# Window attention: score products in the four 64x64 quarters of the array, with one pair of score banks and a third bank for the second norm

## The diff under test

The block-diagonal queries go. Each window and image has a product of its own: 48 channels by 49 queries, with 294 columns of keys. The image chooses the half of the array's rows (partitions 0 or 64) and the PSUM bank, the window of the duo chooses the half of its columns (output partitions 0 or 64). So a duo's scores lie on 113 partitions in one fixed pair of banks, and one table sum of 588 columns takes them; the next duo's products wait for that sum. Softmax and transposes work on 113 partitions, with gap rows of zeros between. The bank that this frees becomes `ps_m[2]`, for outputs, projection and second norm; `ps_m[1]` keeps queries and the values' first half.

```diff
-    "g2": (PP, 1), "be2": (PP, 1), "rel": (2 * N, HN), "masked": (2 * N, 4 * N),
+    "g2": (PP, 1), "be2": (PP, 1), "rel": (QP, HN), "masked": (QP, 4 * N),
...
-        qbd = [sb(f"qbd{a}", [PP, NWC, 2 * N]) for a in range(2)]
+        q = [sb(f"q{a}", [PP, NWC, N]) for a in range(2)]
...
-        ps_s = [ctx.enter_context(nc.psum_tensor(f"ps_s{i}", [128, 512], F32)) for i in range(3)]
+        ps_s = ctx.enter_context(nc.psum_tensor("ps_s", [128, 2, 512], F32))
...
-        ps_m = [ctx.enter_context(nc.psum_tensor(f"ps_m{i}", [128, 512], F32)) for i in range(2)]
+        ps_m = [ctx.enter_context(nc.psum_tensor(f"ps_m{i}", [128, 512], F32)) for i in range(3)]
...
             def scores(n, d, a):
+
                 if d == 0:
-                    pe.wait_ge(q_set, n * 2 + 2)
-                pe.wait_ge(kex_set, n * NWC + 2 * d + 2)
-                for win in (2 * d, 2 * d + 1):
-
-                    if win >= 3:
-                        pe.wait_ge(s_biased, n * NWC + win - 2)
-                    elif at_edges(n)[1]:
-                        pe.wait_ge(s_biased, n * NWC + (-1, 0, -2)[win])
-                    pe.matmul(ps_s[win % 3][0:2 * N, 0:HN], qbd[a][:, win, :],
-                              kex[a][:, win, :, :].rearrange("c h k -> c (h k)"), start=True, stop=True).then_inc(s_mm, 1)
+                    pe.wait_ge(q_set, n + 1)
+                pe.wait_ge(kex_set, n * DUOS + d + 1)
+                if not isinstance(n, int) or n * DUOS + d >= 1:
+                    pe.wait_ge(s_biased, n * DUOS + d)
+                pe.nop(nofuse=True)
+                for u in range(2):
+                    for img in range(2):
+                        win, group = 2 * d + u, slice(BO * img, BO * img + C)
+                        mm = pe.matmul(ps_s[BO * u:BO * u + N, img, 0:HN], q[a][group, win, :],
+                                       kex[a][group, win, :, :].rearrange("c h k -> c (h k)"), start=True, stop=True)
+                mm.then_inc(s_mm, 1)
...
-                        mm = pe.transpose(ps_t[0:2 * N, i, part], s_sb[d % 2][:, i, part], w("ident"))
+                        mm = pe.transpose(ps_t[0:2 * N, i, j * 2 * BO:j * 2 * BO + QP], s_sb[d % 2][:, i, part], w("ident"))
...
-                                           pt[win // 2][:, win % 2, j, img, :], vs[a][:, block, :], start=True, stop=True)
+                                           pt[win // 2][:, img, j, win % 2, :], vs[a][:, block, :], start=True, stop=True)
...
                 pe.wait_ge(o_set, n * 2 + 2)
-                if at_edges(n + 1)[2]:
-                    pe.wait_ge(v_set, n * 2 + 5)
+                if at_edges(n)[1]:
+                    pe.wait_ge(ln2_done, n)
                 for win in range(NWC):
                     for img in range(2):
-                        mm = pe.matmul(ps_m[1][BO * img:BO * img + C, win * N:(win + 1) * N], on[a][:, win, :],
+                        mm = pe.matmul(ps_m[2][BO * img:BO * img + C, win * N:(win + 1) * N], on[a][:, win, :],
                                        w("pick")[:, img * N:(img + 1) * N], start=True, stop=True)
...
                 if before2:
                     variance2(n - 2)
-                    pe.wait_ge(ln2_done, n - 1)
                 if after:
                     pe.wait_ge(ln_done, n + 2)
                     queries(n + 1)
...
-                for i in range(2):
-                    rows = slice(BO * i, BO * i + C)
-                    act.activation(qbd[a][rows, :, i * N:(i + 1) * N], ps_m[1][rows, 0:T2].rearrange("c (w k) -> c w k", w=NWC),
-                                   ACT.Identity, bias=bqs[rows, :]).then_inc(q_set, 1)
+                act.activation(q[a][:, :, :], ps_m[1][0:PP, 0:T2].rearrange("c (w k) -> c w k", w=NWC),
+                               ACT.Identity, bias=bqs[:, :]).then_inc(q_set, 1)
...
-                act.activation(pt[d][:, :, :, :, :].rearrange("q w j i n -> q w (j i n)"), ps_t[0:2 * N, :, 0:HN],
+                act.activation(pt[d][:, :, :, :, :].rearrange("q i j u n -> q i (j u) n"),
+                               ps_t[0:2 * N, :, 0:HEADS * BO].rearrange("q i (g n) -> q i g n", n=BO)[:, :, :, 0:N],
                                ACT.Copy).then_inc(pt_set, 1)
...
-                for k in range(2):
-                    win = 2 * d + k
-                    dve.wait_ge(s_mm, n * NWC + win + 1)
-                    if k == 0 and (not isinstance(n, int) or t >= 2):
-                        dve.wait_ge(t_mm, t - 1)
-                    dve.tensor_tensor(s_sb[i][:, k, :], ps_s[win % 3][0:2 * N, 0:HN],
-                                      bias[:, low, int(win == NWC - 1), :], ALU.add).then_inc(s_biased, 1)
+                dve.wait_ge(s_mm, t + 1)
+                if not isinstance(n, int) or t >= 2:
+                    dve.wait_ge(t_mm, t - 1)
+                dve.tensor_tensor(s_sb[i][:, :, :], ps_s[0:QP, :, 0:HN],
+                                  bias[:, low, int(d == DUOS - 1), :].unsqueeze(1).to_broadcast([QP, 2, HN]),
+                                  ALU.add).then_inc(s_biased, 1)
```

More of the change, by code:

```diff
@@ L93 @@
     "g1": (PP, 1), "be1": (PP, 1), "bq": (PP, 1), "bk": (PP, 1), "bv": (PP, 1), "bp": (PP, 1),
-    "g2": (PP, 1), "be2": (PP, 1), "rel": (2 * N, HN), "masked": (2 * N, 4 * N),
+    "g2": (PP, 1), "be2": (PP, 1), "rel": (QP, HN), "masked": (QP, 4 * N),
     "center": (PP, PP), "sum": (PP, PP), "head": (PP, HEADS), "eps": (PP, 1),
-    "couple": (2 * N, 2), "own": (2 * N, 2 * HD), "ident": (2 * N, 2 * N), "pick": (QP, 2 * N),
+    "couple": (2 * N, 2), "own": (2 * N, 2 * HD), "ident": (QP, QP), "pick": (QP, 2 * N),
 })
@@ L422, in attention @@
         bqs, bks, bvs, bps = sb("bqs", [PP, 1]), sb("bks", [PP, 1]), sb("bvs", [PP, 1]), sb("bps", [PP, 1])
-        bias = sb("bias", [2 * N, 2, 2, HN])
+        bias = sb("bias", [QP, 2, 2, HN])
         xin = [sb(f"xin{a}", [PP, WS, XP]) for a in range(2)]
@@ L434, in attention @@
         ks = sb("ks", [PP, NWC, N])
-        qbd = [sb(f"qbd{a}", [PP, NWC, 2 * N]) for a in range(2)]
+        q = [sb(f"q{a}", [PP, NWC, N]) for a in range(2)]
         kex = [sb(f"kex{a}", [PP, NWC, HEADS, N]) for a in range(2)]
         vs = [sb(f"vs{a}", [2 * N, NWC * 2 * (HEADS // 2), VW]) for a in range(2)]
-        s_sb = [sb(f"s{i}", [2 * N, 2, HN]) for i in range(2)]
-        mx = [sb(f"mx{i}", [2 * N, 2, HEADS]) for i in range(2)]
+        s_sb = [sb(f"s{i}", [QP, 2, HN]) for i in range(2)]
+        mx = [sb(f"mx{i}", [QP, 2, HEADS]) for i in range(2)]
         pt = [sb(f"pt{d}", [2 * N, 2, HEADS // 2, 2, N]) for d in range(DUOS)]
@@ L508, in by_head @@
         def by_head(tile):
-            return tile[:, :, :].rearrange("q w (h k) -> q (w h) k", h=HEADS)
+            return tile[:, :, :].rearrange("q i (h k) -> q (i h) k", h=HEADS)
         def windows(ap):
@@ L573, in _ @@
             for a in range(2):
-                pool.memset(qbd[a][:, :, :], 0.0)
                 pool.memset(xres[a][:, :, :], 0.0)
@@ L604, in shift @@
                 pool.tensor_tensor(by_head(s_sb[1]), by_head(s_sb[1]),
-                                   mx[1][:, :, :].rearrange("q w h -> q (w h)").unsqueeze(2).to_broadcast([2 * N, 2 * HEADS, N]),
+                                   mx[1][:, :, :].rearrange("q i h -> q (i h)").unsqueeze(2).to_broadcast([QP, 2 * HEADS, N]),
                                    ALU.subtract).then_inc(pool_shifted, 1)
@@ L611, in keys @@
                 if at_edges(n)[0]:
-                    pool.wait_ge(s_mm, n * NWC - NWC)
+                    pool.wait_ge(s_mm, n * DUOS - DUOS)
                 for win in range(NWC):
-                    pool.tensor_tensor(kex[a][:, win, :, :],
-                                       ks[:, win, :].unsqueeze(1).to_broadcast([PP, HEADS, N]),
-                                       w("head").unsqueeze(2).to_broadcast([PP, HEADS, N]), ALU.mult).then_inc(kex_set, 1)
+                    ins = pool.tensor_tensor(kex[a][:, win, :, :],
+                                             ks[:, win, :].unsqueeze(1).to_broadcast([PP, HEADS, N]),
+                                             w("head").unsqueeze(2).to_broadcast([PP, HEADS, N]), ALU.mult)
+                    if win % 2 == 1:
+                        ins.then_inc(kex_set, 1)
             def normalize2(n, m, a):
@@ L750, in project @@
                 pe.wait_ge(ot_set, n + 1)
-                misc(1, w("wp"), ot[:, :, :], proj_mm)
+                misc(2, w("wp"), ot[:, :, :], proj_mm)
             def center2(n, a):
                 pe.wait_ge(x2_set, n + 1)
-                misc(1, w("center"), xo[a][:, :, :], center2_mm)
+                misc(2, w("center"), xo[a][:, :, :], center2_mm)
             def variance2(n):
                 pe.wait_ge(sq2_split, n + 1)
-                sum_squares(1, sq2_hi, sq2_lo, var2_mm)
+                sum_squares(2, sq2_hi, sq2_lo, var2_mm)
             def body(n, m, a, low):
@@ L818, in _ @@
             values(n, 1, 1)
-            pe.wait_ge(ln2_done, n)
             outputs(n, 1)
```

(42 more changed lines are left out.)

## What the kernel has to compute

```python
h = _layer_norm(x, ln1_g, ln1_b)
h = jnp.roll(h, (-SHIFT, -SHIFT), axis=(1, 2))
xw = _window_partition(h, WS).reshape(-1, N, C)          # WS = 7, N = 49, C = 48
qkv = xw @ w_qkv + b_qkv                                 # 6 heads of 8 channels
attn = jnp.einsum('whnd,whmd->whnm', q * SCALE, k)
attn = attn + rel_bias[None]                             # and -100 between regions at the edges
attn = jax.nn.softmax(attn, axis=-1)
o = jnp.einsum('whnm,whmd->whnd', attn, v)
x = shortcut + (o @ w_proj + b_proj)                     # rolled back
y = _layer_norm(x, ln2_g, ln2_b)
```

## The kernel as it stood

| | |
|---|---|
| time, median of 3 runs (lowest to highest) | 3708.64 us (3707.18 to 3715.95) |
| the profiled execution's own time, its span | 3707.4 us, 3705.6 us |
| busy over the span: TensorE, its weight loads | 93%, 65% |
| busy over the span: VectorE, ScalarE, GpSimd | 77%, 64%, 55% |
| busy from 1500 to 2000 us, inside the attention: TensorE, VectorE, ScalarE, GpSimd | 473.50, 392.13, 378.14, 334.99 us |
| granted TensorE clock from 1500 to 2000 us | 1.00 |

### Profiler output for the unedited kernel

One profiled execution on the slowest core, in us unless ns is written; L12 is line 12 of the kernel. 1 busy time (PEld: TensorE's weight loads), 2 busy tenths in 40 slices (PEclk: granted clock), 3 DMA queues, 4 the chain that ended last, 5 costly groups with the idle time before them and its releaser, 6 DMA issues. The chain is left out here.

```text
span 3705.6 us, 94419 instructions
## 1 busy us (share of the span) xinstructions
PE 3445.4 (93%) x31796; PEld 2390.5 (65%) x31796; DVE 2853.4 (77%) x4885; ACT 2389.6 (64%) x4324; POOL 2047.7 (55%) x2188
## 2 busy tenths in 40 slices
PE   6898879999999999999999999999599999999998
PEld 3566557667667667667667667666366666666665
DVE  4543457777777777777777777777599999999998
ACT  3432337777777777777777777777366666666665
POOL 1110146666666666666666666666255555555554
PEclk8898789999999999999999999999799999999999
DMA  4331021111111111111111111111566665666663
GB/s 113 105 103 44 22 61 40 38 35 39 38 34 39 38 35 39 38 34 39 38 34 39 38 34 39 38 34 37 82 109 113 109 108 99 105 105 112 111 104 62
DMA packets 235789, 230.18 MB, mean 62 GB/s; under 512 B 118064, under 2 KB 230704, under 8 KB 232624
## 3 DMA queue, kind: packets, MB, share of 16 engines
q1 hardware_dynamic: 235696, 229.14, 30.6%
HBM read 151.26 MB, written 77.76 MB: 62 GB/s over the span
## 5 line engine op out<-in xcount | busy, mean ns | idle before, releaser
L614 POOL TENSOR_TENSOR kex<-ks,cw 112x294 f32<-112x294 f32 x1024 | 734.2, 750 | 232.8 <-ACT ks L866 232.8
L674 PE MATMUL ps_s<-kex,qbd 112*98 112x294 f32 x2048 | 592.4, 411 | 0.0
L1256 POOL TENSOR_TENSOR ya_lo<-ya,ya_hi 128x464 fp32r<-128x464 f32 x224 | 284.4, 1270 | 310.1 <-DVE ya_hi L1426 210.4
L1013 DVE TENSOR_TENSOR s<-ps_s,bias 98x294 f32<-98x294 f32 x1024 | 434.9, 454 | 14.1 <-PE ps_s L674 2.2
L674 PEld LDWEIGHTS ps_s<-kex,qbd 112*98 112x98 f32 x2048 | 318.4, 165 | 165.3 <-issue 80.2
L889 ACT ACTIVATE pt<-ps_t 98x588 f32<-98x588 f32 x512 | 338.1, 660 | 120.2 <-PE ps_t L685 114.5
L1025 DVE TENSOR_REDUCE mx<-s 98x12 f32<-98x588 f32 x512 | 390.8, 763 | 13.2
L1262 POOL TENSOR_TENSOR hid_a_lo<-hid_a,hid_a_hi 128x448 fp32r<-128x448 f32 x224 | 298.1, 1331 | 183.9 <-ACT hid_a_hi L1353 183.9
L1029 DVE TENSOR_TENSOR s<-s,mx 98x588 f32<-98x588 f32 x384 | 388.5, 1012 | 13.1
L685 PEld LDWEIGHTS ps_t<-cw,s 98*98 98x98 f32 x3072 | 300.6, 127 | 101.8 <-issue 46.9
L882 ACT ACTIVATE s<-s 98x588 f32<-98x588 f32 x512 | 354.4, 692 | 4.5 <-DVE s L1029 1.4
(11 more groups left out here) (164 smaller groups left out, 7186.2 us busy)
## 6 DMA issues: line engine op xcount, KB each, us to landing
ya<-y_chunks SPq DMA_DIRECT2D x64, 532.9 KB, 6.4
y_chunks<-y SPq DMA_DIRECT2D x256, 76.1 KB, 1.8
xin<-x_chunks SPq DMA_DIRECT2D x256, 73.5 KB, 2.5
xres<-x_chunks SPq DMA_DIRECT2D x256, 73.5 KB, 1.9
x_chunks<-xo SPq DMA_DIRECT2D x256, 73.5 KB, 1.8
out<-xr SPq DMA_DIRECT2D x32, 588.0 KB, 5.4
yb<-y_chunks SPq DMA_DIRECT2D x96, 177.6 KB, 8.1
xr<-x_chunks SPq DMA_DIRECT2D x32, 514.5 KB, 5.7
```

The costliest lines, as they stand in the source:

```text
L614: pool.tensor_tensor(kex[a][:, win, :, :], ks[:, win, :].unsqueeze(1).to_broadcast([PP, HEADS, N]), w("head").unsqueeze(2).to_broadcast([P ...
L674: pe.matmul(ps_s[win % 3][0:2 * N, 0:HN], qbd[a][:, win, :], kex[a][:, win, :, :].rearrange("c h k -> c (h k)"), start=True, stop=True).th ...
L1013: dve.tensor_tensor(s_sb[i][:, k, :], ps_s[win % 3][0:2 * N, 0:HN], bias[:, low, int(win == NWC - 1), :], ALU.add).then_inc(s_biased, 1)
```

## On the chip

The changed kernel takes 3671.26 us (median of 4 runs, 3670.09 to 3681.1) beside 3709.57 us for the kernel before in the same comparison: ratio 0.99, 95% interval 0.9879 to 0.9921. That is 38 us, where the prediction had about 104.

What follows compares the result with a forecast made beforehand. TensorE was taken as busiest, but in a loop with ScalarE, GpSimd and VectorE. Terms 0.25, 0.35, -0.1 and 0.2 to 0.4 us gave 0.7 to 0.9 us a chunk, about 100 us over 128 chunks: 3605 us, range 3510 to 3680.

Steps and rivals of the forecast that it cites:

- The four score records of 1.16 us become about 0.6 us.: TensorE's score products of a duo: eight quarter records, if all four quarters run side by side, take about 0.6 us.
- the cost of going and coming back: Switching TensorE into the quarter products and out again: charged at 0.2 us a duo.
- The row on which side by side rested: Trace of column halves: twelve 448-column records in 2.48 us, 0.21 us each, against 0.37 us for one full-width record.
- The wait of 0.73 us for the second norm's logarithm goes with the third bank.: Ahead of the query product: the 0.73 us wait for that logarithm was to disappear with the third bank.
- Ahead of the value rows TensorE keeps 0.25 us; GpSimd's copy of h hardly moves.: Value rows wait for GpSimd's copy of h; most TensorE savings ahead become waiting, 0.25 us a chunk kept.
- Behind them 0.35 us from one duo, less 0.1 for the transposes.: Behind GpSimd's copy of h: one duo's products save 0.35 us net, six longer transposes cost 0.1 us.
- One query activation fewer and the table sum of 588 columns help ScalarE and VectorE by 0.2 to 0.4 us.: Less work on ScalarE and VectorE was to save perhaps 0.2 to 0.4 us of a chunk.

## Review

### Why the direction was right and the size wrong

The change made the kernel faster by 38 us, 1%, where about 104 us had been forecast.

**The main cause of the gain: the quarter products run side by side.** With them undone and the rest of the change kept, the kernel took 3710.67 us, the time of the kernel before (ratio 1.0003). Computing the four products of a duo a second time in place lengthened the step up to the next product by 0.49 us, for eight records of 294 columns; of the full-width form, four such records took 0.99 us up to the next product. A record of a quarter thus costs 0.06 us and a full-width one 0.25. All four quarters, by rows as well as by columns, therefore work at once. The Trainium skill (TensorEngine Tiling (Array Packing), Tiling Modes, Key Properties) says that different tiles can execute weight loads and matmuls in parallel; these runs agree.

**The main cause of the small size: over a third of the chunk is not set by TensorE, and what is saved in the rest is largely taken back.** TensorE's score work fell by 1.77 us a chunk (4.62 to 2.85), the chunk by 0.40. The products of duos 1 and 2 lie in a stretch between ScalarE's copy of duo 3's transposes and the end of h, which was 5.83 us before and 5.82 after, since GpSimd's subtraction of duo 1's maxima ends it. Duos 0 and 3 save 0.34 and 0.36 us; entering and leaving the quarters and the longer transposes take 0.46 us back, and 0.15 us come from GpSimd's copy of h, which ends earlier. Eight score records added in TensorE's wait for h cost nothing (3660.91 us), the same records added in duo 0 cost 56 us (3727.34 us).

Step by step:

- *"The four score records of 1.16 us become about 0.6 us."* Right in kind: eight records take 0.71 us. But the step counts up to the next product, and there 0.99 or 1.00 us became 0.64 or 0.65: 0.35 us saved, where the forecast reckoned with 0.56 ahead of the cost of going and coming back. The row on which side by side rested did not show it by itself. The 0.37 us of the full-width record there is the duration of a float32r record, and such records follow each other every 0.21 us in the same stretch (3001.61, 3001.82, 3002.03 us), just as the 0.21 us of the halves. Only beside the float32 score products do halves come out faster: four records of 294 columns in 0.99 us make 0.38 us for one of 448 (an estimate, by proportion).
- *"The wait of 0.73 us for the second norm's logarithm goes with the third bank."* It went from the program but not from the time: h had come almost at the same moment. The logarithm ended 0.05 us behind h (1614.00 and 1613.95 us). The wait ahead of the query product is now 1.01 us and belongs to h, and with the third bank but the old products it was 0.72 us, also for h. A wait with one name in the profile had two enders.
- *"Ahead of the value rows TensorE keeps 0.25 us; GpSimd's copy of h hardly moves."* From the query product to the value rows 3.17 us became 2.82, 0.35 us, and the copy did move: it ends 2.92 us after the end of h, where it was 3.19. Right in order of size.
- *"Behind them 0.35 us from one duo, less 0.1 for the transposes."* From the value rows to the centering 5.77 us became 5.57, but centering and transposes of duo 3, the first products behind the quarters, took 0.16 us more up to ScalarE's copy. Together 0.04 us for a forecast of 0.25: the duo's saving was reckoned too large, and these last 0.16 us were not in the sum.
- *"One query activation fewer and the table sum of 588 columns help ScalarE and VectorE by 0.2 to 0.4 us."* **This is the step that failed.** The table sum did become shorter (0.76 us for 588 columns; the two of 0.45 us before overlapped and took 0.82), and the query activation takes ScalarE 0.59 us a chunk instead of two of 0.59, but the stretch in which this could count moved by 0.01 us. It ends with h, and h ended 0.42 us after GpSimd's subtraction of duo 1's maxima both before and after. With that subtraction moved to VectorE the stretch fell to 5.68 us. With ScalarE's rstd, the factor of the first norm that h needs, moved forward as well it fell to 5.09; with rstd moved forward and the subtraction left on GpSimd it stayed at 5.83.

Worked out anew from the steps: 0.35 us gained up to the value rows and 0.20 up to the centering, 0.16 lost behind it, 0.01 gained in the long stretch, 0.40 us a chunk. Over the 124 steady chunks this is 50 us. That 38 were measured lies at the ends of the loop: its first three chunks became 8.2 us longer, with a granted clock of 0.58 instead of 0.95 from 520 to 545 us, and 5.0 us more went ahead of the loop and behind it. The prediction took every one of the 128 chunks for a steady one; what made the clock fall there is open.

### What to carry to other kernels

Before a saving on the busiest engine is counted, follow one period of the loop from an event to the same event in the next period, and count only the instructions that lie between waits that nothing else covers. If the periods alternate, compare like with like: here two kinds of chunk differ by 0.10 us, a quarter of the gain. 93% busy did not make TensorE the bound here, and four equal savings a period, 1.77 us together, were worth 0.40. A wait whose named ender is removed is worth only the time until the next ender: look for the second one in the same row of events. And when a step keeps its length to 0.01 us through several changes, look at what else ends a constant time before it.

### What the runs showed that was not expected

- VectorE and GpSimd hold each other up. VectorE's h takes 0.57 us while GpSimd is idle, 0.72 us when it starts 0.30 us before the end of GpSimd's subtraction, and 1.31 us when it starts 0.88 us before it; the end of h is 0.42 or 0.43 us behind the end of the subtraction in both of these. In the other direction GpSimd's split of the squares took 1.33 us instead of 1.01 when VectorE's subtraction was running as it began. The Trainium skill (SBUF — State Buffer, Who interferes with whom) says that a VectorE instruction with two SBUF inputs contends with a GpSimd instruction that reads SBUF. It calls the ports that the two engines share an exclusive lock, and says that the order of issue decides who blocks. The numbers of h agree: its end moves with the end of the subtraction and not with its own start.
- Going in and out of the quarters has a price that only the starts show. From the query product to the scores the time rose by 0.16 us, of which the longer transposes are 0.06 (0.74 for 0.68 us); from the projection to the scores it rose by 0.08 us; and the first full-width product behind the scores took 0.91 us for 0.82. The Trainium skill (TensorEngine Tiling (Array Packing), Tiling Modes, Key Properties) says that changing the tiling mode drains TensorE. The trace shows about 0.1 us each way here, which fits; that it is a drain is not shown.
